# Projections of an attention layer: row normalisation moved to GpSimd, the middle part of v to VectorE

**Trace summary.** One profiled execution on the slowest core, in us unless ns is written; L12 is line 12 of the kernel. 1 busy time (PEld: TensorE's weight loads), 2 busy tenths in 40 slices (PEclk: granted clock), 3 DMA queues, 4 the chain that ended last, 5 costly groups with the idle time before them and its releaser, 6 DMA issues.

```text
span 407.3 us, 10993 instructions
## 1 busy us (share of the span) xinstructions
PE 379.3 (93%) x3788; PEld 362.2 (89%) x3788; DVE 302.6 (74%) x689; ACT 259.4 (64%) x478; POOL 182.2 (45%) x164
## 2 busy tenths in 40 slices
PE   5899978999999998779899999999999999999996
PEld 4799977888988887459899999999999999999896
DVE  5699977899889888687937649293764829389586
ACT  4488977888888889998515445251544525152595
POOL 1456676877877877668350311305040130500044
PEclk9989995899999999999999999999999999999999
DMA  7647899666757580102058531404132140300023
GB/s 220 210 143 226 257 263 260 159 165 186 193 161 203 148 287 28 41 6 103 4 171 171 183 103 38 168 0 147 59 103 103 44 162 0 103 2 1 6 87 118
DMA packets 44101, 51.21 MB, mean 126 GB/s; under 512 B 3655, under 2 KB 37925, under 8 KB 44069
## 3 DMA queue, kind: packets, MB, share of 16 engines
q1 hardware_dynamic: 42980, 49.74, 41.8%
q10 hardware_dynamic: 1088, 1.05, 0.9%
HBM read 36.95 MB, written 8.45 MB: 111 GB/s over the span
## 4 chain that ended last, share of the span: by engine, by line
PE 73%; DVE 12%; ACT 7%; issue 4%; DMA 2%; POOL 1%; DVEq 0%; SPq 0%; ACTq 0%; POOLq 0%
PE ps L1428 19%; PE ps L1432 18%; PE ps L1430 18%; DVE mneg L1088 5%; PE ps L1505 3%; PE ps L1707 2%; PE ps L1791 2%; PE ps L1447 2%; PE ps L1543 1%; PE ps L1544 1%; PE ps L1697 1%; ACT x2n L862 1%; PE ps L1606 1%; DVE o L1166 1%; ACT p L815 1%
## 5 line engine op out<-in xcount | busy, mean ns | idle before, releaser
L666 POOL TENSOR_TENSOR w_lo<-w1raw,w_hi 128x2048 fp32r<-128x2048 f32 x7 | 36.6, 5229 | 119.4 <-ACT w_hi L896 119.4
L639 POOL TENSOR_TENSOR p_lo<-p,p_hi 128x512 f16<-128x512 f32 x64 | 74.3, 1167 | 22.3 <-ACT p_hi L823 21.8
L958 ACT ACTIVATE h<-ps,const_t 128x528 f32<-128x528 f32 x64 | 44.8, 700 | 39.0 <-PE ps L1432 35.2
L1428 PE MATMUL ps<-xs_hi,w_hi 128*128 128x264 f32 x256 | 52.5, 284 | 1.5 <-ACT h L958 1.2
L1428 PE MATMUL ps<-h_hi,w_hi 128*128 128x264 f32 x256 | 52.9, 288 | 0.0
L1432 PE MATMUL ps<-xs_hi,w_lo 128*128 128x264 f32 x256 | 52.6, 284 | 0.0
L1430 PE MATMUL ps<-xs_lo,w_hi 128*128 128x264 f32 x256 | 52.5, 284 | 0.0
L1430 PE MATMUL ps<-h_lo,w_hi 128*128 128x264 f32 x256 | 52.2, 285 | 0.0
L1432 PE MATMUL ps<-h_hi,w_lo 128*128 128x264 f32 x256 | 52.1, 285 | 0.0
L901 ACT ACTIVATE w_hi<-w2raw 128x2048 fp32r<-128x2048 f32 x7 | 13.4, 1920 | 58.4 <-PE ps L1432 58.4
L1396 DVE TENSOR_SCALAR xsel<-ps,const_t 128x528 f32 (+1 forms) x16 | 12.3, 768 | 48.1 <-PE ps L1432 48.0
(11 more groups left out here) (205 smaller groups left out, 1040.8 us busy)
## 6 DMA issues: line engine op xcount, KB each, us to landing
w1raw<-in_L_ffn_w_dram SPq DMA_DIRECT2D x8, 1024.0 KB, 5.0
w2raw<-in_L_ffn_w_dram SPq DMA_DIRECT2D x8, 1024.0 KB, 5.1
vring<-vparts SPq DMA_DIRECT2D x8, 400.0 KB, 3.4
qk_scratch<-qparts SPq DMA_DIRECT2D x16, 192.0 KB, 2.4
qk_scratch<-kparts SPq DMA_DIRECT2D x16, 192.0 KB, 2.5
qst<-qk_scratch SPq DMA_DIRECT2D x16, 192.0 KB, 3.0
kst<-qk_scratch SPq DMA_DIRECT2D x16, 192.0 KB, 3.5
hot_t<-rank_rows SPq DMA_DIRECT2D x8, 264.0 KB
```

The source lines that it names most:

```text
L639: pool.tensor_tensor(p_lo[r][:, heads, :], p32[:, g], p_hi[r][:, heads, :], ALU.subtract).then_inc(plo_ready, 1)
L666: pool.tensor_tensor(w1_lo[:], w1raw[:], f32(w1_hi[:]), ALU.subtract).then_inc(w1lo_ready, W1_PIECES)
L958: act.activation(h32[m % 2][:], ps[:, 2 * (m % 2):2 * (m % 2) + 2, 0:HALF], ACT.Gelu, bias=b1_col(e, m)).then_inc(gelu_done, 1)
L1428: pe.matmul(outs[j], hi, rhs_hi[j], start=first, stop=False)
```

**Timings so far.**

| what | us |
|---|---|
| median of 3 runs | 407.96 |
| lowest and highest run | 405.58, 409.21 |
| the profiled execution | 409.09 |
| span of its records | 407.3 |
| PE busy | 379.3 (93%) |
| DVE busy | 302.6 (74%) |
| ACT busy | 259.4 (64%) |
| POOL busy | 182.2 (45%) |

**Computes.**

```python
# x, ctx: (16, 128, 256) f32; 16 heads of 16; 8 experts, hidden 1024
def xattn(query, key, value):          # Q, K, V by Wq, Wk, Wv with biases, 16 heads
    scores = einsum('bhqd,bhkd->bhqk', Q, K) / sqrt(16)
    return (softmax(scores) @ V).reshape(...) @ Wo + bo
x = x + tanh(g_xattn[0]) * xattn(layernorm(x), ctx, ctx)
# expert-choice FFN: each expert takes its 33 best tokens of a batch
x = x + tanh(g_ffn[0]) * ffn(layernorm(x))
```

**Change tried.** The normalised rows of x of pairs 2 to 7 are made by GpSimd instead of VectorE, at the start of each pair's turn on GpSimd; those of pairs 0 and 1 stay on VectorE. The middle part of v is made by VectorE instead of ScalarE, behind the inverse deviation of the next statistics, and the last one behind the loop. Mean and variance, deviation and inverse deviation have two buffers, and a semaphore tells GpSimd that the inverse deviation is there. GpSimd's loop over pairs is written out instead of rolled.

```diff
     stats2 = keep("stats2", [P, NB, 6], F32)
-    mean_var = keep("mean_var", [P, 2, 2], F32)
-    std = keep("std", [P, 2], F32)
-    rstd = keep("rstd", [P, 2], F32)
+    mean_var = [keep(f"mean_var{r}", [P, 2, 2], F32) for r in range(2)]
+    std = [keep(f"std{r}", [P, 2], F32) for r in range(2)]
+    rstd = [keep(f"rstd{r}", [P, 2], F32) for r in range(2)]
     mean_var2 = keep("mean_var2", [P, NB, 2], F32)
...
     c_landed = [sem(f"c_landed{r}") for r in range(2)]
-    ln_stats, ln_std, xn_ready = sem("ln_stats"), sem("ln_std"), sem("xn_ready")
+    ln_stats, ln_std, rstd_ready, xn_ready = sem("ln_stats"), sem("ln_std"), sem("rstd_ready"), sem("xn_ready")
     tx_done, tc_done = sem("tx_done"), sem("tc_done")
...
     def shift2(i, c, k):
         return i + (c + k) // 2, (c + k) % 2
+    def rows_in(i, r):
+        return [x2_all[:, bass.ds(4 * i + 2 * r + c, 1), :].rearrange("p o d -> p (o d)") for c in range(2)]
+    def norm_in(eng, i, r):
+        p = 2 * i + r
+        eng.wait_ge(rstd_ready, p + 1)
+        need(eng, tx_done, p - 1)
+        for c in range(2):
+            ins = eng.tensor_scalar(xn[r][:, c, :], rows_in(i, r)[c], mean_var[r][:, c, 0:1], rstd[r][:, c:c + 1],
+                                    ALU.subtract, ALU.mult)
+        ins.then_inc(xn_ready, 1)
...
         def stage_a(i):
+            last = i == NP // 2 - 1
             for r in range(2):
                 p = 2 * i + r
+                if not last:
+                    norm_in(pool, i + 1, r)
                 low_v(i + r - 1, 1 - r)
...
-        rounds(pool, NP // 2, stage_a)
+        for i in range(NP // 2):
+            stage_a(i)
         low_v(NP // 2 - 1, 1)
...
         def ln_root(i, r):
             act.wait_ge(ln_stats, p + 1)
-            act.activation(std[:], mean_var[:, :, 1], ACT.Sqrt, bias=eps[:, 0:1]).then_inc(ln_std, 1)
+            act.activation(std[r][:], mean_var[r][:, :, 1], ACT.Sqrt, bias=eps[:, 0:1]).then_inc(ln_std, 1)
...
             act.activation(hi[r][:].rearrange("p k t -> p (k t)"), ps[:, bank, :], ACT.Copy).then_inc(ready, 1)
-        def middle_v(i, r):
-            p = 2 * i + r
-            if within(p, NP):
-                act.wait_ge(vrest_ready, p + 1)
-                act.activation(vparts[:, bass.ds(2 * p, 2), :, DK:2 * DK], vrest[r][:].rearrange("p c (h d) -> p c h d", d=DK),
-                               ACT.Copy).then_inc(v_mid, 1)
...
                 high_qk(i, r, 0)
-                middle_v(i + r - 1, 1 - r)
                 high_qk(i, r, 1)
...
         row_max(0, 0)
-        middle_v(NP // 2 - 1, 1)
         act.wait_ge(small_landed, 16 * 6)
...
-        def rows_in(i, r):
-            return [x2_all[:, bass.ds(4 * i + 2 * r + c, 1), :].rearrange("p o d -> p (o d)") for c in range(2)]
         def stats_in(i, r):
...
         def means_in(r, done):
             dve.sem_inc(passed, 1)
-            dve.bn_aggr(mean_var[:, 0, :], stats[:, 0, :])
-            dve.bn_aggr(mean_var[:, 1, :], stats[:, 1, :]).then_inc(ln_stats, 1)
+            dve.bn_aggr(mean_var[r][:, 0, :], stats[:, 0, :])
+            dve.bn_aggr(mean_var[r][:, 1, :], stats[:, 1, :]).then_inc(ln_stats, 1)
         def roots_in(i, r):
-            dve.wait_ge(ln_std, 2 * i + r + 1)
-            return step.mark(dve.reciprocal(rstd[:], std[:]))
-        def norm_in(i, r, done):
             p = 2 * i + r
-            step.wait(done)
-            need(dve, tx_done, p - 1)
-            for c in range(2):
-                ins = dve.tensor_scalar(xn[r][:, c, :], rows_in(i, r)[c], mean_var[:, c, 0:1], rstd[:, c:c + 1],
-                                        ALU.subtract, ALU.mult)
-            ins.then_inc(xn_ready, 1)
+            dve.wait_ge(ln_std, p + 1)
+            need(dve, xn_ready, p - 1)
+            dve.reciprocal(rstd[r][:], std[r][:]).then_inc(rstd_ready, 1)
...
+        def middle_v(i, r):
+            p = 2 * i + r
+            if within(p, NP):
+                dve.wait_ge(vrest_ready, p + 1)
+                dve.tensor_copy(vparts[:, bass.ds(2 * p, 2), :, DK:2 * DK],
+                                vrest[r][:].rearrange("p c (h d) -> p c h d", d=DK)).then_inc(v_mid, 1)
         def maxima(i, u, g):
...
         def whole_norm(i, r):
             means_in(r, stats_in(i, r))
-            norm_in(i, r, roots_in(i, r))
+            roots_in(i, r)
+            norm_in(dve, i, r)
...
                 if not last:
-                    norm_in(i + 1, r, roots_in(i + 1, r))
+                    roots_in(i + 1, r)
+                middle_v(i + r - 1, 1 - r)
                 if last and r:
...
-        step.rounds(NP // 2, stage_a, 4, tail=1)
+        step.rounds(NP // 2, stage_a, 2, tail=1)
+        middle_v(NP // 2 - 1, 1)
...
         def low_max(i, u):
```

**After the run.** The kernel now needs 0.83% more time.

| | us |
|---|---|
| before, median of 17 runs | 407.79 (405.15 to 410.04) |
| after, median of 17 runs | 410.71 (410.2 to 414.71) |
| ratio after to before | 1.0083, 95% interval 1.0061 to 1.0105 |
| profiled execution after, its span | 410.2, 408.2 |

A forecast was written before the change was run, and what follows sets the result against it. The prediction took TensorE to set the pace, about 5.2 us a pair. It summed -0.4 for buffer lags, +0.3 at the head and +0.5 at the tail to +0.4 us, forecasting 408.3 us, range 406.0 to 411.0.

The forecast's parts named there:

- the price of the operation: In the pair loop, two normalisations take GpSimd 0.9 to 1.2 us a pair, making its pair 4.4 to 4.7 us.
- the bad side: A GpSimd normalisation of 1.2 us makes its pair 5.9 us, six pairs losing 4 us; slower by over 1%: 0.12.
- the slack of the rows: In the pair loop, GpSimd's normalised rows are needed only for the next pair's transposes; no loss claimed there.
- the tail: From 57 to 75 us, the last cast of v behind VectorE's last subtraction of v adds about 0.5 us.
- The head: At TensorE's wait for the rows of pair 2, 0.72 us before, slower GpSimd loses 0.2 to 0.5 us.
- the relief of VectorE and ScalarE: In the steady projections, lighter VectorE and ScalarE save only small lags of late-freed buffers, 0.4 us in all.

**Why the prediction was wrong.**

The prediction said 408.3 us, no change that can be measured. The median came to 410.71, inside the range of 406.0 to 411.0, but the ratio to before is 1.0083 (1.0061 to 1.0105): a loss of some 3 us where 0.4 was forecast.

- **The main cause, with its numbers.** In the loop over the eight pairs of batches, the two normalisations of a pair take GpSimd 2.4 to 2.6 us where VectorE took 0.73, on the path from the inverse deviation to TensorE's transposes and in a queue that this fills. From TensorE's transposes of x of pair 1 to those of pair 7 it went 35.67 us instead of 30.85. With the normalised rows on GpSimd and the cast of v back on ScalarE the kernel took 411.01 us (1.0076, 1.0046 to 1.0106), the whole loss; with the rows back on VectorE and the cast left there, 406.81 us (0.9992, 0.997 to 1.0013).
- **The step that failed first: the price of the operation.** The prediction put a normalisation on GpSimd at 0.45 to 0.6 us, between a copy and a subtraction of two tiles, and so GpSimd's pair at 4.4 to 4.7 us, under TensorE's 5.2. In the loop a normalisation took 1.28 us on average and the pair 5.9 to 6.0 us. By itself, with no other engine at work, it takes 1.22 us, beside 0.40 us for the copy and 0.72 us for the subtraction of the same 128x256. A tile against scalars is a form of its own there and lies outside the two that bounded it. The prediction's sentence on the bad side had the right price and pace (1.2 us each, 5.9 us a pair); it put the loss at 4 us in six equal steps, while of the 4.8 us measured from pair 1 to pair 7 1.8 came at the wait for the first rows from GpSimd. It was not what the prediction held likely: slower by over 1% had a chance of 0.12. The Trainium skill (GPSIMD Engine Reference, 4.1 Engine selection) has operations with one input on GpSimd at roughly line rate; beside the 0.41 us that VectorE takes for a normalisation of this size the copy's 0.40 us may be read so, the normalisation's 1.22 us may not, and the measurement decides.
- **The step that failed second: the slack of the rows.** "Needed only for the next pair's transposes" was true, and no slack was left: the inverse deviation comes after the low parts of the next pair, and 2.5 us later is too late. Three runs show it, one profiled execution each, by the time from the transposes of pair 1 to those of pair 7 (30.85 us before, 35.67 after). With GpSimd's subtractions of q and k cut to an eighth, GpSimd waited 0.80 to 2.05 us for the inverse deviations of pairs 4 to 7, TensorE still waited 0.94 and 1.16 us for the rows of two of them, and the pairs still took 35.48 us: a shorter queue alone gave little back, 1.0 us of 3.3 from pair 3 to pair 7 and nothing before. (Between pairs 2 and 3 that run had TensorE at the lower clock for longer, and took 0.9 us more there than the changed kernel.) With the statistics made one turn earlier and GpSimd's work whole they took 33.23 us, half of the loss back, 1.65 us of it at the rows of pair 2; the queue stayed full at 5.8 us a pair, and TensorE went on waiting 0.45 to 0.63 us for the rows of pairs 4 to 7. That kernel took 407.66 us (0.9983, 0.9951 to 1.0014), no longer slower than before, but helped by the shorter stretch behind the pairs that the tail, below, explains. With both edits the pairs took 30.72 us. So there are two limits of nearly the same length, and while either stands the pairs cost more than before; the theory that the full queue alone explains the loss did not hold.
- **The head**, the wait for the first rows that GpSimd makes, was in the prediction with 0.2 to 0.5 us lost. TensorE's wait for the rows of pair 2 went from 0.72 to 2.48 us, 1.8 us more, by the same mis-sized price (2.43 us on GpSimd for 0.73 on VectorE).
- **The tail**, the stretch behind the pairs, was sized at +0.5 us, for one more cast of v in VectorE's queue. From the transposes of pair 7 to the row maxima of the first scores it took 14.98 us and not 13.56, 1.4 us more, since the casts meet GpSimd's subtractions and take 0.95 to 1.28 us: with the cast back on ScalarE it took 13.48 us, and where the cut subtractions left the casts at 0.42 to 0.43 us, 14.40. (By the high part of pair 7 the growth is 2.5 us, 13.91 against 11.38, as the high part followed the transposes by 1.1 us there and by 2.2 before.) But from the first to the sixth row of maxima 3.75 us came back (26.61 against 30.36), which the prediction did not have. Of that 1.3 us lies in the step from the first to the second maxima, with the split of the output bias: 0.29 and 0.42 us instead of 1.20 and 1.34, as it now runs clear of GpSimd. Another 2.0 us lies in the next step, 4.79 us instead of 6.81, where TensorE's granted clock was 0.96 and not 0.50, that is at 2.4 GHz for most of it and not at 1.2. Why the clock rose sooner was not tried. All runs with the cast on VectorE have this gain, and the one with the cast on ScalarE (29.99 us, clock 0.55 in that step) has not. The prediction's reading that VectorE works without a gap from 57 to 75 us held for 57.2 to 66.7; in the whole stretch it was busy for 13.90 of 18 us.
- **What held.** TensorE set the pace before, and the relief of VectorE and ScalarE shortens the pairs by next to nothing: with both limits away, in the kernel with the q and k subtractions cut and the statistics early, pairs 1 to 7 took 30.72 us against 30.85. With one of a pair's two batches normalised on GpSimd and the other on VectorE, which relieves ScalarE alone, they took 31.85 us, and the time was 406.85 us (0.9972, 0.9951 to 0.9992). The predicted range held the median, 410.71 us, but by its width and not by its sum.

**What to carry to other kernels.**

Before work moves to another engine, find the price of that very form of instruction on it: operands (tile, scalar from memory, constant) and number of operations, not the nearest row by size. Then check two things, not one: that the engine's sum for a round stays under the pace, and that the path from the last input to the first reader still fits into it. Making the inputs a round earlier gives back what the path costs, not what a full queue costs; here that was half of the loss in the pairs.

**What the hardware showed beyond that.**

In the kernel after, a cast of 128x512 from SBUF to SBUF on VectorE takes 0.40 us when no subtraction of two tiles runs on GpSimd, and otherwise ends about 0.3 us after GpSimd's subtraction. Here are VectorE's casts of two pairs, and GpSimd's subtraction beside the second:

```profile
29.88 0.40 DVE L1085 CAST vparts<-vrest 128x512 f32 x1
...
35.06 1.17 DVE L1085 CAST vparts<-vrest 128x512 f32 x1
...
34.78 1.17 POOL L641 TENSOR_TENSOR kparts<-krest,kparts 128x512 bf16<-128x512 f32 x1
```

The second cast ends at 36.23 us, GpSimd's subtraction at 35.95. VectorE's operations with an operand in PSUM, such as the remainders of q and k (0.47 to 0.49 us each, in the kernels before and after), are not stretched by it. A normalisation on GpSimd can hold a cast too: with the statistics a turn earlier three casts that ran beside one took 0.66 to 0.81 us. The Trainium skill (GPSIMD Engine Reference, 8. Key points) says that GpSimd shares its SBUF interfaces with VectorE and contends with instructions in a two-port mode or with two SBUF inputs; the trace agrees for the subtraction of the output bias, which has two SBUF inputs (0.42 us against 1.34). The cast's 0.40 against 1.17 us fits as well, though no run here shows in which mode it runs. It goes the other way too: a normalisation on GpSimd took 1.22 us alone and 1.61 us beside VectorE's normalisation and cast.
